# Expert-sorted rows in 20 packed tiles with 27 visits, and index columns read in place

**Profiler page.** The page is one execution under the profiler, slowest core; times in us unless marked ns, Lnnn a source line. Parts: engine busy times, 40 slices in busy tenths (PEclk is TensorE's granted clock), DMA queues, the critical chain, the costliest instruction groups (busy, mean ns, idle before and its releaser), DMA issues.

```text
span 691.0 us, 12281 instructions
## 1 busy us (share of the span) xinstructions
PE 675.6 (98%) x4041; PEld 409.6 (59%) x4042; DVE 313.7 (45%) x709; ACT 296.6 (43%) x432; POOL 201.0 (29%) x218
## 2 busy tenths in 40 slices
PE   9999999999999999999999999999998999999994
PEld 4667676675556666666655555556654555555552
DVE  5898887468365553443306775523225311011110
ACT  5776565503475554545615434422106422222220
POOL 3302001059200111111212443331006754554442
PEclk9999999999999999999999999999999999999998
DMA  9610000005342232001110323135536766666653
GB/s 252 160 63 1 2 1 1 5 12 184 122 154 90 68 114 91 31 30 40 50 59 2 122 69 115 62 121 176 172 105 194 202 137 133 118 128 126 134 105 46
DMA packets 17761, 65.60 MB, mean 95 GB/s; under 512 B 2354, under 2 KB 2694, under 8 KB 13755
## 3 DMA queue, kind: packets, MB, share of 16 engines
q1 hardware_dynamic: 6929, 35.40, 16.0%
q0 software_dynamic: 7776, 21.24, 14.7%
q10 hardware_dynamic: 3018, 8.46, 3.6%
HBM read 49.80 MB, written 15.28 MB: 94 GB/s over the span
## 4 chain that ended last, share of the span: by engine, by line
PE 89%; ACT 3%; DVE 2%; POOL 2%; issue 1%; DMA 1%; POOLq 0%; ACTq 0%; DVEq 0%; SPq 0%
PE ps L1441 71%; PE ps L1617 6%; PE ps L1546 4%; PE ps L1763 3%; PE ps L1600 1%; PE ps L1667 1%; DMA got<-hid,gcur 1%; PE ps L1477 1%; ACT wslots L514 1%; PE ps L1490 1%; DMA x_sb<-x 1%; PE ps L1658 0%; DVE st L869 0%; ACT z L536 0%; ACT ft L686 0%
## 5 line engine op out<-in xcount | busy, mean ns | idle before, releaser
L1441 PE MATMUL ps<-wslots,heT 128*128 x648 | 145.9, 382 | 0.9 <-ACT heT L780 0.6
L1441 PE MATMUL ps<-wslots,fT 128*125 128x512 f16 x480 | 107.1, 380 | 0.3
L1441 PEld LDWEIGHTS ps<-wslots,heT 128*128 128x128 f16 x648 | 63.8, 98 | 72.3 <-issue 3.5
L1441 PE MATMUL ps<-fT,wslots 128*128 128x417 f16 (+1 forms) x576 | 102.4, 340 | 0.0
L1441 PEld LDWEIGHTS ps<-wslots,fT 128*125 128x125 f16 (+1 forms) x480 | 64.4, 136 | 35.6 <-DVE fT L1143 0.5
L1441 PEld LDWEIGHTS ps<-fT,wslots 128*128 128x128 f16 x576 | 55.9, 97 | 45.4
L832 DVE SCALAR_TENSOR_TENSOR wslots<-stage,wslots 128x2048 f16<-128x2048 f32 x30 | 69.9, 2333 | 25.8 <-ACT wslots L514 25.8
L1407 DVE COPY heT<-ps 128x1024 f16<-128x1024 f16 x27 | 18.7, 691 | 117.0 <-PE ps L1763 117.0
L434 POOL TENSOR_TENSOR he<-h,he 125x512 f16<-125x512 f32 x20 | 23.1, 1155 | 157.0 <-ACT he L706 157.0
L514 ACT ACTIVATE wslots<-stage 128x2048 f16<-128x2048 f32 x30 | 57.0, 1904 | 26.0 <-DVE acc L1399 17.7
L479 POOL DMA_INDIRECT out<-y,scur x27 | 44.0, 1630 | 61.0 <-ACT y L802 41.6
(11 more groups left out here) (253 smaller groups left out, 873.8 us busy)
## 6 DMA issues: line engine op xcount, KB each, us to landing
stage<-weights SPq DMA_DIRECT2D x31, 1024.0 KB, 4.9
hid<-he ACTq DMA_DIRECT2D x10, 500.0 KB
out<-acc ACTq DMA_DIRECT2D x10, 250.0 KB
x_sb<-x SPq DMA_DIRECT2D x1, 1120.0 KB
x_sb<-x SPq DMA_DIRECT2D x1, 672.0 KB
out<-pad ACTq DMA_DIRECT2D x2, 256.0 KB, 2.2
x_sb<-x SPq DMA_DIRECT2D x1, 448.0 KB
got<-hid,gcur POOLq DMA_INDIRECT x27, 5.0
```

What stands on the lines that cost most here:

```text
L1441: ins = pe.matmul(out_ap, left(lh, k), right(rh, k), start=start and k + lh + rh == 0, stop=stop and k == blocks - 1 and lh == 1)
```

**Starting point.**

| what | value |
|---|---|
| time, median of 3 runs | 692.76 us (692.2 to 693.35) |
| the profiled execution: its time, its span | 692.77 us, 691.0 us |
| TensorE busy over the span | 675.6 us (98%) |
| VectorE, ScalarE, GpSimd busy | 313.7, 296.6, 201.0 us |
| matmuls of the experts' products | 648, from 512.7 to 681.8 us |
| transposes of gathered rows | 432, from 468.6 to 671.6 us |
| granted TensorE clock, mean | 0.994 |

**Reference program.**

```python
h_expert = _swiglu(flat @ expert_in_w.T)          # 1250 x 1024
topv, topi = jax.lax.top_k(e_probs, K)            # K = 2 of 8 experts for each row
topv = topv / (topv.sum(-1, keepdims=True) + 1e-08)
disp = g_idx[:, None] * EG + topi
comb = jnp.zeros((S, E)).at[rows, disp].add(topv)
for e in range(E):
    routed = routed + comb[:, e:e + 1] * (h_expert @ expert_out_weight[e].T)   # 1024 -> 512
return out_shared + routed
```

**Patch.** The routed rows are laid one behind the other, so that the experts share tiles: 2500 rows fill 20 tiles. A tile in which one expert ends and the next begins is multiplied once for each of them (a visit), with 27 visits in all; rows of another expert are scattered to spare rows. Turned tiles are held in a ring of nine places, whose place is read with the expert's from one word. VectorE's slot arithmetic gives both a tile and a visit for each row. The loops of GpSimd, ScalarE and VectorE over the tiles are written out, and the gathers and scatters take their index columns from `gidx` and `sidx` directly. The last seven visits of TensorE have no transposes between them. Part of the diff:

```diff
...
-MAX_TILES = (2 * N_NODES + EXPERTS * 127) // 128
-JW = 32
+TILES = -(-2 * N_NODES // 128)
+VISITS = 2 * N_NODES // 128 + EXPERTS
+JW = VISITS + 1
+FULL = TILES - 1
+HELD, HELD_AT, HELD_ROUND = 9, 13, 17
+
+
+def held_at(t):
+    return (t % HELD + HELD_AT) % HELD_ROUND
...
-        heT = [r.put("heT0", [128, 2, HB, 128], F16), again(r_g).put("heT1", [128, 2, HB, 128], F16)]
+        heT = region(top, (HELD_ROUND + 1) * 2 * HB * 128 * 2).put("heT", [128, HELD_ROUND + 1, 2, HB, 128], F16)
...
-        gcur = small.put("gcur", [128, 2], U32)
-        scur = small.put("scur", [128, 2], U32)
...
-            def fetch(i, b):
-
-                j = 2 * i + b
-                pool.tensor_copy(gcur[:, b:b + 1], gidx[:, bass.ds(j, 1)]).then_inc(idx_ok, 1)
-                pool.wait_ge(idx_ok, j + 1)
-                pool.sem_inc(passed, 1)
+            def fetch(t):
+
+                if t >= 2:
+                    pool.wait_ge(tr_ps, t - 1)
                 pool.indirect_dma_start(
-                    out=got[:, b, :], out_offset=None, in_=hid_dram[:, :],
-                    in_offset=bass.IndirectOffsetOnAxis(ap=gcur[:, b:b + 1], axis=0)).then_inc(got_ok[b], 16)
-
-            def put(i, b):
-
-                j = 2 * i + b
-                if later(i, b, 2):
-                    pool.wait_ge(added[b], 16 * i)
-                    pool.sem_inc(passed, 1)
-                pool.tensor_copy(scur[:, b:b + 1], sidx[:, bass.ds(j, 1)]).then_inc(idx2_ok, 1)
-                pool.wait_ge(idx2_ok, j + 1)
-                pool.wait_ge(y_ok, j + 1)
-                pool.sem_inc(passed, 1)
+                    out=got[:, t % 2, :], out_offset=None, in_=hid_dram[:, :],
+                    in_offset=bass.IndirectOffsetOnAxis(ap=gidx[:, t:t + 1], axis=0)).then_inc(got_ok[t % 2], 16)
+
+            def put(v):
+
+                if v >= 2:
+                    pool.wait_ge(added[v % 2], 16 * (v // 2))
+                pool.wait_ge(y_ok, v + 1)
                 pool.indirect_dma_start(
-                    out=out[:, :], out_offset=bass.IndirectOffsetOnAxis(ap=scur[:, b:b + 1], axis=0),
-                    in_=y[:, b, :], in_offset=None, compute_op=ALU.add).then_inc(added[b], 16)
-
-            fetch(0, 0)
-            fetch(0, 1)
-            pool.wait_ge(tr_ps, 1)
-            fetch(1, 0)
+                    out=out[:, :], out_offset=bass.IndirectOffsetOnAxis(ap=sidx[:, v:v + 1], axis=0),
+                    in_=y[:, v % 2, :], in_offset=None, compute_op=ALU.add).then_inc(added[v % 2], 16)
+
+            for t in range(3):
+                fetch(t)
             for b in range(2):
                 pool.wait_ge(acc_out[b], 16 * T // 2)
             pool.wait_ge(pad_out, 32)
-
-            def step(i, ahead=True):
-                for b in range(2):
-                    if ahead:
-                        pool.wait_ge(tr_ps, 2 * i + b + 2)
-                        fetch(i + 1 + b, 1 - b)
-                    put(i, b)
-            n_pairs = MAX_TILES // 2
-            step(0)
-            with pool.Fori(1, n_pairs - 1) as i:
-                step(i)
-            step(n_pairs - 1, ahead=False)
-            put(n_pairs, 0)
+            for v in range(VISITS):
+                if v + 3 < TILES:
+                    fetch(v + 3)
+                put(v)
...
-            def turned_hi(i, b):
-
-                j = 2 * i + b
-                act.wait_ge(tr_ps, j + 1)
-                if later(i, b, 2):
-                    act.wait_ge(ex_ps, j - 1)
-                act.activation(heT[b][:, 0, :, :], ps16[:, 4 + 2 * b, :].rearrange("p (h n) -> p h n", h=HB),
+            def turned_hi(t):
+
+                act.wait_ge(tr_ps, t + 1)
+                if t >= HELD:
+                    act.wait_ge(ex_ps, t - HELD + EXPERTS)
+                act.activation(heT[:, held_at(t), 0, :, :],
+                               ps16[:, 4 + 2 * (t % 2), :].rearrange("p (h n) -> p h n", h=HB),
                                ACT.Copy).then_inc(ht_hi, 1)
 
             sout(0)
-            turned_hi(0, 0)
+            turned_hi(0)
             act.wait_ge(slots_ok, 1)
             act.wait_ge(si_lo, 24)
             for i in range(1, T // 2):
@@ -793,26 +780,19 @@
             for b in range(2):
                 act.wait_ge(acc_out[b], 16 * T // 2)
 
-            def weighted(i, b):
-
-                j = 2 * i + b
-                act.wait_ge(ex_ps, j + 1)
-                if later(i, b, 2):
-                    act.wait_ge(added[b], 16 * i)
-                act.activation(y[:, b, :], ps[:, b, :], ACT.Copy, scale=wsl[:, bass.ds(j, 1)]).then_inc(y_ok, 1)
-
-            def routed(i, units=0):
-                for b in range(2):
-                    turned_hi(i, 1) if b == 0 else turned_hi(i + 1, 0)
-                    if b < units:
-                        split_hi(2 * i + (U_LATE + b), 2 * i + (SLOT_LATE + b))
-                    weighted(i, b)
-            routed(0, 2)
-            routed(1, 2)
-            routed(2, 1)
-            with act.Fori(3, MAX_TILES // 2) as i:
-                routed(i)
-            weighted(MAX_TILES // 2, 0)
+            def weighted(v):
+
+                act.wait_ge(ex_ps, v + 1)
+                if v >= 2:
+                    act.wait_ge(added[v % 2], 16 * (v // 2))
+                act.activation(y[:, v % 2, :], ps[:, v % 2, :], ACT.Copy, scale=wsl[:, v:v + 1]).then_inc(y_ok, 1)
+
+            for v in range(VISITS):
+                if v + 1 < TILES:
+                    turned_hi(v + 1)
+                if v < LATE:
+                    split_hi(U_LATE + v, SLOT_LATE + v)
+                weighted(v)
...
-                link(dve.tensor_scalar(n_e, n_e, 1.0, None, ALU.max))
+                n_e, incl, off, ones8, full, first = (rt[:, 8, k, :] for k in range(6))
+                link(dve.tensor_copy(n_e, ps[0:P, 6, 128:128 + EXPERTS]))
                 link(dve.memset(ones8, 1.0))
                 link(dve.tensor_tensor_scan(incl, ones8, n_e, 0.0, ALU.mult, ALU.add))
-                link(dve.tensor_tensor(start_e, incl, n_e, ALU.subtract))
+                link(dve.tensor_tensor(off, incl, n_e, ALU.subtract))
+                filled = rt[:, 6:8, :, :].rearrange("p a t e -> p (a t e)")[:, 0:EXPERTS * FULL]\
+                    .rearrange("p (e k) -> p e k", e=EXPERTS)
+                link(dve.tensor_tensor(
+                    filled, off.rearrange("p (e k) -> p e k", k=1).broadcast_to((P, EXPERTS, FULL)),
+                    thr[:, 1:TILES].rearrange("p (e k) -> p e k", e=1).broadcast_to((P, EXPERTS, FULL)), ALU.is_ge))
+                dve.tensor_copy(thr[:, TILES:TILES + EXPERTS - 1], off[:, 1:EXPERTS])
+                link(dve.tensor_reduce(full, filled, AX.X, ALU.add))
+
+                link(dve.tensor_tensor(first, full, iop[0:P, 0:EXPERTS], ALU.add))
...
+                held, round1, again1, round2, again2 = (rt[0:1, 0:6, :, :].rearrange("p a t e -> p (a t e)")
+                                                  [:, JW * k:JW * (k + 1)] for k in range(5))
+                link(dve.tensor_tensor(held, iop[0:1, 0:JW], e, ALU.subtract))
+                for at, out_at, by in ((HELD_ROUND - HELD_AT, round1, -HELD_ROUND), (HELD, again1, HELD_ROUND - HELD),
+                                       (HELD + HELD_ROUND - HELD_AT, round2, -HELD_ROUND),
+                                       (2 * HELD, again2, HELD_ROUND - HELD)):
+                    ins = dve.tensor_scalar(out_at, held, float(at), float(by), ALU.is_ge, ALU.mult)
+                link(ins)
+                link(dve.tensor_scalar(held, held, float(HELD_AT), None, ALU.add))
+                dve.tensor_tensor(held, held, round1, ALU.add)
+                link(dve.tensor_tensor(again1, again1, again2, ALU.add))
+                link(dve.tensor_tensor(round2, round2, again1, ALU.add))
+                link(dve.tensor_tensor(held, held, round2, ALU.add))
+                link(dve.scalar_tensor_tensor(out=home, in0=held, scalar=256.0, in1=home, op0=ALU.mult, op1=ALU.add))
...
+                steps_n = FULL + EXPERTS - 1
                 link(dve.tensor_tensor(ge16[:, :, :],
-                                       slot_f.rearrange("p (n j) -> p n j", j=1).broadcast_to((P, 2 * T, JW + 1)),
-                                       thr[:, :].rearrange("p (n j) -> p n j", n=1).broadcast_to((P, 2 * T, JW + 1)),
-                                       ALU.is_ge))
-                link(dve.tensor_reduce(j_f, ge16[:, :, 1:], AX.X, ALU.add))
+                                       slot_f.rearrange("p (n j) -> p n j", j=1).broadcast_to((P, 2 * T, steps_n)),
+                                       thr[:, 1:1 + steps_n].rearrange("p (n j) -> p n j", n=1)
+                                       .broadcast_to((P, 2 * T, steps_n)), ALU.is_ge))
+                dve.tensor_reduce(v_f, ge16[:, :, :], AX.X, ALU.add)
+                link(dve.tensor_reduce(j_f, ge16[:, :, 0:FULL], AX.X, ALU.add))
...
```

(103 more changed lines are left out.)

**After the run.** The kernel now needs 1.0% less time.

The changed kernel takes 685.67 us (median of 4 runs, 685.3 to 686.03), beside 692.87 us for the kernel before: a ratio of 0.9897, 95% interval 0.988 to 0.9914, so 7.2 us less. The profiled executions have spans of 691.0 and 683.7 us.

The account below looks back on a forecast made before the run. The prediction took TensorE to bound the stage, its chain of waits running through the matmuls until the last product. It summed 692.8 - 6.2 (turns) - 3.0 (stall) = 683.6 us, with a range of 681.0 to 687.5 us.

Parts of the forecast that it names:

- seven turns of 16 transposes: TensorE's chain in the last stage: turning 20 tiles instead of 27 takes seven turns of 0.89 us off, 6.2 us.
- the slot arithmetic: VectorE: the added arithmetic runs beside the shared expert's product, where TensorE is the busier engine; counted as zero.
- the closer scatters: Last seven visits: a result is scattered every 5.2 us with two buffers, which GpSimd should keep up with.
- the tail: Behind the last matmul: claimed to stay as it was, with no gain counted.
- Second term: Early in the stage: index columns read in place remove most of TensorE's 2.22 us wait; 3 us counted, at most 4.3.
- the gather could run 2 to 3 us sooner: GpSimd's gather at 528.31 us: without the 2.38 us index copy it can be issued roughly 2 to 3 us sooner.
- The slow product: TensorE's product behind the 2.22 us wait: 7.04 us against 5.24 us later, claimed to go with the wait.
- nothing else is hidden between products: TensorE's steps: two products back to back take 10.37 us, so only the transposes, 0.89 us, stand between products.
- run-time places: Rival at TensorE's sequencer: each of 648 matmuls held back 20 ns, 13 us, ending near 697 us; chance of slower 0.06.

**Why the prediction was right, and which terms were mis-sized.**

The changed kernel takes 685.67 us, 7.2 us less than the kernel before, and seven turns of 16 transposes that leave TensorE's path are the main cause, with 6.6 us. The forecast was 683.6 us, 9.2 us under the kernel before: 6.2 us for transposes that fall away and 3.0 us for a shorter stall, with nothing for the slot arithmetic, the closer scatters and the tail.

**Main cause: seven turns of 16 transposes leave TensorE's path.** The prediction took 7 x 0.89 = 6.2 us for them, since TensorE bounds the stage and does transposes and products one after the other. Right, and 0.4 us too low. With 112 transposes put back alone in front of the last seven products, and no gather or copy with them, the kernel took 692.17 us, a ratio of 1.000 to the kernel before, where the changed kernel has 0.9897. That is 7.1 us by the ratios; in the traces the last matmul ends 6.4 us later, and the seven turns with their gaps took 6.55 us, 0.94 us each.

**Second term: the stall near 530 us.** The prediction counted 3 us for reading the index columns in place, of at most 4.3 us. The mechanism is there. Before, an index copy on GpSimd took 2.38 us and TensorE waited 2.22 us for gathered rows; after, the wait is 0.47 us. The step that fell short is that the gather could run 2 to 3 us sooner. Its issue starts 2.3 us sooner, at 525.98 instead of 528.31 us, but takes 2.35 instead of 1.00 us, and the transposes of its rows start 1.4 us sooner, at 532.76 instead of 534.16 us. GpSimd's timeline in the kernel after:

```profile
...
522.71 2.97 POOL L477 DMA_INDIRECT out<-y,sidx  x1 [2.06 <-ACT y L788]
525.98 2.35 POOL L468 DMA_INDIRECT got<-hid,gidx  x1 [0.30 <-issue]
530.53 0.98 POOL L468 DMA_INDIRECT got<-hid,gidx  x1 [0.30 <-issue]
...
```

Both the slow copy and the slow gather stand beside a 2.29 us weight split of VectorE with two inputs in SBUF (525.16 to 527.45 us before, 525.18 to 527.47 us after). The copy ended 0.03 us behind the split and the gather's issue 0.86 us behind it. The kernel before shows the same again: a copy of 2.70 us that ends 0.03 us behind the split of 531.80 us, and a gather of 2.68 us that ends 0.88 us behind that of 539.12 us. Without a split beside them gathers take 0.94 to 1.00 us and these copies at most 0.79 us in this stage. What had held back the copy now holds back the gather's issue, which ends at 528.33 instead of 529.31 us. The Trainium skill, "SBUF — State Buffer", section "SBUF: two separate sides", says that VectorE and GpSimd share a port pair under an exclusive lock, held for the full instruction, also by a VectorE instruction with two SBUF inputs against a GpSimd one that reads SBUF; the ends of these instructions agree with it, though the copy is recorded as starting 0.06 us ahead of its split, and no run here moved the split away.

With the index columns read in place alone, in the kernel with 27 padded tiles, the kernel took 690.29 us, a ratio of 0.9973 (0.9962 to 0.9983): 1.9 us. It had gained 3.2 us by the transposes behind the fourth product, so the 3 us were reached there, and 0.8 us was given back in the next three steps, in longer gaps between transposes and product; most of it stands in one step, where TensorE's load of a word took 0.87 instead of 0.30 us. In the changed kernel 2.6 us were left at the fifth product.

The slow product was TensorE's clock: between 536 and 539 us of the kernel before the granted clock is 0.50, the level of 1.2 GHz, just after the 2.22 us of waiting and the gaps around it (columns as in the stretches above: us, busy us of each engine, granted clock, DMA share, GB/s):

```profile
...
536.00:539.00 3.00, 3.00 (x8) 1.03 (x7) 0.00 (x0) 2.09 (x2) 1.93 (x3) 0.50 0.99 259
...
```

After, with a wait of 0.47 us, it stays at 1.00, the level of 2.4 GHz, and the product takes 5.35 instead of 7.04 us. The Trainium skill, "TensorE: Matmul & The Clock Gate", Part 1, describes the throttled clock as the default that activity releases; the trace agrees.

**The step that was missing: TensorE's sequencer**, which loads values into registers, works out addresses and passes waits ahead of the array. From two products back to back in 10.37 us the prediction concluded that nothing else is hidden between products, and it named run-time places as the way to a slower kernel, at 20 ns for each of 648 matmuls. Neither holds. A matmul in a running product costs nothing more: nine products in a row take 46.63 us, 216 ns a matmul. But behind 16 short transposes the sequencer has 1.1 us to load the word, take it apart, pass the waits and form the addresses. Before this took about 1.2 us, and with the ring's place it takes 1.35 to 1.5 us. The steps behind the fifth product grew from 6.12 to 6.29 us: 14 x 0.17 = 2.4 us. With two fixed places in turn instead of the ring, the last ten of these 14 steps were 6.12 us again and the whole stretch was 1.6 us shorter; the kernel took 683.62 us (ratio 0.9881, not clear of the changed kernel's 0.9897 by the times alone). With the word read ahead of the transposes and the ring kept, all of them were 6.07 us and it took 681.77 us (ratio 0.9852, clear of 0.9897). The ring and its places in memory were the same in that run, so neither packing nor the places made the steps longer.

**The sum.** By the two traces: 7 turns with their gaps, 7 x 0.94 = 6.6 us; less 2.4 us of longer steps; plus 2.6 us up to the fifth product; plus 0.5 us behind the last: 7.3 us. The prediction's 9.2 us have 0.4 us too little for the turns, 0.4 us too much for the stall, and neither the 2.4 us of the sequencer nor the 0.5 us of the tail. The time, 685.67 us, lay in its range of 681.0 to 687.5 us; but no term of the sum stood for the sequencer's 2.4 us, and it is partly luck that the total is only 1.9 us off: the other misses went both ways.

**What stays open.** Why the tail is 0.5 us shorter was not shown. With 27 tiles it was 8.80 us, and 8.53 us with the index columns in place; the four traces with 20 tiles have 8.19 to 8.30 us. Why single loads of the word took 0.63 and 0.87 us was not tried either. Nor was it separated how much of the 1.5 us is the load, the arithmetic and the waits: with the transposes put back in front of products that have no waits for turned planes, the steps were mostly 6.07 to 6.13 us despite the ring, which suggests that the waits have a share.

**What to carry to other kernels.**

On an engine that is busy throughout, count the instructions that leave its queue: 112 transposes were worth 6.4 to 7.1 us here, and the seven gathers that fell away with their bytes and the copies of their turned planes nothing that showed. Before an operand's place becomes a run-time value, look at how much array work stands between the last long matmul and the product, and put the load of the value ahead of it; moving the load was worth 3 us more. Taking away a slow instruction on a contended engine may only pass its delay to the next one.
